# One chunk-only step less at the start, and small operations of the norm and the exponents on other engines

### Which function is being tuned?

```python
x = x + attention(layernorm(x), ctx, ctx)    # 32 query heads, 8 key/value heads, D = 16
h = layernorm(x)
gate = mx_linear(h, w_gate)                  # q_act(h) @ q_w(w_gate).T, w_gate (2048, 512)
up = mx_linear(h, w_up)
x = x + mx_linear(silu(gate) * up, w_down)

def quantize_mx(x):                          # per block of 32 along the last axis
    e = floor(log2(max(abs(block)))) - 2
    return round_and_clip(block / 2**e) * 2**e
```

### What does the change do?

The first batch is taken up one step later against the loop (FIRST goes from -10 to -9), and so the weights, which begin with the first step, come one step later against the attention. The exponents of the weights have four buffers, not three. The inverse of the shared exponent of the activations is a subtraction on GpSimd in all steps before LONE, where it was a multiply-add on VectorE. For batches 0 and 7 the variance plus epsilon and the shift of the second norm are computed on VectorE, and GpSimd keeps the power alone. The residual of the feed-forward network is added by VectorE straight from PSUM for tiles that end at step STEPS or later, no longer only from LONE on. ScalarE starts a weight load at the head of a step, not after that step's absolute value. At one step of the end ScalarE computes a normalised tile before its Silu.

```diff
@@ -68,8 +68,8 @@
 LAG_FFN = LAG_LN2 + 3
 LAG_DOWN = LAG_FFN + 2
 STEPS = B * KV
-DELAYS = (6, 5, 0, 0, 2, 2, 2, 2)
-Q_OFFSETS = ((6, 7, 8), (5, 6, 7), (0, 3, 4), (0, 3, 4), (3, 4, 7), (3, 4, 7), (3, 4, 7), (3, 4, 7))
+DELAYS = (7, 5, 0, 0, 2, 2, 2, 2)
+Q_OFFSETS = ((7, 8, 9), (5, 6, 7), (0, 3, 4), (0, 3, 4), (3, 4, 7), (3, 4, 7), (3, 4, 7), (3, 4, 7))
 FIRST = LAG_STATS + DELAYS[0]
 LAST = STEPS + LAG_DOWN + 2
 LONE = STEPS + LAG_EXP
@@ -78,6 +78,7 @@
              {"y": LONE + 5, "max": LONE + 5, "y8": LONE + 5, "yq": LONE + 6, "h": LONE + 7})
 W_STEPS = range(FIRST, FIRST + 24)
 LATE = 2
+SHORT = (0, B - 1)
 DOWN_SCALE = -32.0
 
 
@@ -153,9 +154,10 @@
         late_x = xr[:, B - LATE:B].rearrange("p b c e -> p (b c e)")
         wnat = [late_x[:, CH * i:CH * i + CH] for i in range(2)] + [sb("wspare", [P, CH], F32)[:, :]]
         winv = [sb(f"winv{i}", [P, WB], F32) for i in range(2)]
-        wexp = [sb(f"wexp{i}", [P, WB], F32) for i in range(3)]
+        wexp = [sb(f"wexp{i}", [P, WB], F32) for i in range(4)]
         wmax = sb("wmax", [P, WB], F32)
         wtop = sb("wtop", [P, WB], F32)
+        utop = sb("utop", [P, NBK], F32)
 
         scores_ps = [ps(f"scores{i}", [P, 2 * S]) for i in range(3)]
         gate_ps = ps("gate_ps", [P, IB])
@@ -326,7 +328,7 @@
 
         def by_vector(v):
 
-            return v + LAG_DOWN + 1 >= LONE
+            return v + LAG_DOWN + 1 >= STEPS
 
         def chunk(s, lag):
 
@@ -474,12 +476,18 @@
             pool.wait_ge(va_one, 1)
             pool.wait_ge(half_set, 1)
             gp.memset(wtop[:, :].bitcast(U32), (254 + 2) << 23).then_inc(top_set, 1)
-            pool.wait_ge(top_set, 1)
+            gp.memset(utop[:, :].bitcast(U32), (254 - 4) << 23).then_inc(top_set, 1)
+            pool.wait_ge(top_set, 2)
 
             def scale_u(s):
 
                 v = stage(s, LAG_FFN + 1)
                 if v is not None and v < STEPS - 1:
+                    if s < LONE:
+                        pool.wait_ge(u_exped, v + 1)
+                        pool.wait_ge(u8_done, v)
+                        gp.tensor_tensor(u_inv[:, :].bitcast(U32), utop[:, :].bitcast(U32), u_exp[v % 2][:, :].bitcast(U32),
+                                         ALU.subtract).then_inc(u_inved, 1)
                     pool.wait_ge(u_inved, v + 1)
                     pool.wait_ge(u8c_done, v)
                     gp.tensor_tensor(blocks(u8), blocks(u[v % 2]), spread(u_inv[:, :]), ALU.mult, saturate=False).then_inc(u8_done, 1)
@@ -488,6 +496,11 @@
 
                 t = norm(s, "y8")
                 if t is not None:
+                    if t < NC * (B - 1):
+                        pool.wait_ge(y_exped, t + 1)
+                        pool.wait_ge(y8_done, t)
+                        gp.tensor_tensor(y_inv[:, :].bitcast(U32), utop[:, :].bitcast(U32), y_exp[:, :].bitcast(U32),
+                                         ALU.subtract).then_inc(y_inved, 1)
                     pool.wait_ge(y_inved, t + 1)
                     pool.wait_ge(y8c_done, t)
                     gp.tensor_tensor(blocks(y8), blocks(y), spread(y_inv[:, :]), ALU.mult, saturate=False).then_inc(y8_done, 1)
@@ -495,7 +508,11 @@
             def second_scale(s):
 
                 b = second_stats(s)
-                if b is not None:
+                if b in SHORT:
+                    pool.wait_ge(l2_veps, b + 1)
+                    pool.wait_ge(l2_done, NC * b)
+                    gp.tensor_tensor(rstd2[:, :], veps2[:, :], neghalf[:, :], ALU.pow).then_inc(l2_rstd, 1)
+                elif b is not None:
                     pool.wait_ge(l2_aggr, NC * (b + 1))
                     gp.tensor_scalar(veps2[:, :], meanvar2[:, :, 1], EPS, None, ALU.add).then_inc(l2_veps, 1)
                     pool.wait_ge(l2_veps, b + 1)
@@ -558,7 +575,7 @@
                     pool.wait_ge(w_exp, n + 1)
                     if n >= 2:
                         pool.wait_ge(w_norm, n - 1)
-                    gp.tensor_tensor(winv[n % 2][:, :].bitcast(U32), wtop[:, :].bitcast(U32), wexp[n % 3][:, :].bitcast(U32),
+                    gp.tensor_tensor(winv[n % 2][:, :].bitcast(U32), wtop[:, :].bitcast(U32), wexp[n % 4][:, :].bitcast(U32),
                                      ALU.subtract).then_inc(w_inv, 1)
                     pool.wait_ge(w_inv, n + 1)
                     if n >= 2:
@@ -567,7 +584,7 @@
                 n = chunk(s, 2)
                 if n is not None:
                     pool.wait_ge(w_clipped, n + 1)
-                    gp.tensor_tensor(blocks(wq[n % 3]), blocks(wq[n % 3]), spread(wexp[n % 3][:, :]), ALU.mult).then_inc(w_scaledback, 1)
+                    gp.tensor_tensor(blocks(wq[n % 3]), blocks(wq[n % 3]), spread(wexp[n % 4][:, :]), ALU.mult).then_inc(w_scaledback, 1)
                 second_scale(s)
                 restore_u(s)
                 add_down(stage(s, LAG_DOWN + 2))
@@ -591,7 +608,6 @@
                 add_heads(uses[1])
                 restore_y(s)
                 restore_u(s)
-                add_down(stage(s, LAG_DOWN + 2))
                 scale_y(s)
                 second_scale(s)
 
@@ -710,9 +726,6 @@
                     if n >= 1:
                         act.wait_ge(w_rounded, n)
                     sc.activation(wabs[:, :], wy[n % 2], ACT.Abs, scale=MAG).then_inc(w_abs, 1)
-                    if n + 3 < NCHUNK:
-                        act.wait_ge(w_max, n + 1)
-                        load_weights(n + 3)
 
             for n in range(3):
                 load_weights(n)
@@ -723,6 +736,11 @@
                               ACT.Copy, scale=0.0, bias=1.0).then_inc(k_ones, 1)
             for s in range(FIRST, LONE):
                 uses = extra_uses(s)
+                n = chunk(s, 1)
+                if n is not None and n + 3 < NCHUNK:
+                    act.wait_ge(w_norm, n + 1)
+                    act.wait_ge(w_max, n + 1)
+                    load_weights(n + 3)
                 exps(s, 0)
                 copy_down(s)
                 tanh_gate(s)
@@ -777,8 +795,11 @@
                                       ACT.Copy).then_inc(va_set, 1)
             for s in range(LONE, LAST):
                 attended(s)
+                if s == LATE_NORM[0]["y"]:
+                    normalise(s)
                 silu_gate(s)
-                normalise(s)
+                if s != LATE_NORM[0]["y"]:
+                    normalise(s)
                 copy_h(s)
                 copy_u(s)
 
@@ -838,9 +859,9 @@
                 n = chunk(s, 0)
                 if n is not None:
                     dve.wait_ge(w_max, n + 1)
-                    if n >= 3:
-                        dve.wait_ge(w_scaledback, n - 2)
-                    exponent(wexp[n % 3][:, :], wmax[:, :]).then_inc(w_exp, 1)
+                    if n >= 4:
+                        dve.wait_ge(w_scaledback, n - 3)
+                    exponent(wexp[n % 4][:, :], wmax[:, :]).then_inc(w_exp, 1)
 
             def weights_add(s):
                 n = chunk(s, 1)
@@ -904,13 +925,14 @@
                     dve.wait_ge(uq_done, vb - 1)
                     exponent(u_exp[vb % 2][:, :], late_max).then_inc(u_kept, 1)
 
-            def inverse_u(s):
-
-                vb = stage(s, LAG_FFN + 1)
-                if vb is not None:
-                    dve.wait_ge(u_exped, vb + 1)
-                    dve.wait_ge(u8_done, vb)
-                    inverse(u_inv[:, :], u_exp[vb % 2][:, :], 4).then_inc(u_inved, 1)
+            def add_residual(s):
+
+                v = stage(s, LAG_DOWN + 1)
+                if v is not None and v % NB == NB - 1 and by_vector(v):
+                    xt = xr[:, v // NB // NC, v // NB % NC]
+                    dve.wait_ge(down_done, v + 1)
+                    dve.wait_ge(out_done, v // NB)
+                    ve.scalar_tensor_tensor(xt, down_ps, DOWN_SCALE, xt, ALU.mult, ALU.add).then_inc(out_done, 1)
 
             def second_stats_rows(s):
 
@@ -930,6 +952,19 @@
                     for c in range(NC):
                         dve.wait_ge(l2_stats, NC * bs + c + 1)
                         ve.bn_aggr(meanvar2[:, c], stats2[:, c]).then_inc(l2_aggr, 1)
+                    if bs in SHORT:
+                        dve.wait_ge(l2_aggr, NC * (bs + 1))
+                        dve.wait_ge(l2_rstd, bs)
+                        ve.tensor_scalar(veps2[:, :], meanvar2[:, :, 1], EPS, None, ALU.add).then_inc(l2_veps, 1)
+
+            def second_shift(s):
+
+                bs = second_stats(s)
+                if bs in SHORT:
+                    dve.wait_ge(l2_aggr, NC * (bs + 1))
+                    dve.wait_ge(l2_rstd, bs + 1)
+                    dve.wait_ge(l2_done, NC * bs)
+                    ve.scalar_tensor_tensor(shift2[:, :], meanvar2[:, :, 0], -1.0, rstd2[:, :], ALU.mult, ALU.mult).then_inc(l2_shift, NC)
 
             def multiply_gate(s):
 
@@ -977,19 +1012,12 @@
                     dve.wait_ge(yq_done, t)
                     exponent(y_exp[:, :], y_max[:, :]).then_inc(y_exped, 1)
 
-            def inverse_y(t):
-
```

(18 more changed lines are left out.)

### What did one profiled run look like?

The page is one execution under the profiler, slowest core; times in us unless marked ns, Lnnn a source line. Parts: engine busy times, 40 slices in busy tenths (PEclk is TensorE's granted clock), DMA queues, the critical chain, the costliest instruction groups (busy, mean ns, idle before and its releaser), DMA issues.

```text
span 547.8 us, 10593 instructions
## 1 busy us (share of the span) xinstructions
PE 453.9 (83%) x3306; PEld 237.7 (43%) x3360; DVE 481.5 (88%) x961; ACT 363.3 (66%) x665; POOL 342.0 (62%) x416
## 2 busy tenths in 40 slices
PE   0525466768788999999999999999999999898995
PEld 0213233334344554555455555555554545443442
DVE  5888999999988999889899999899989897667775
ACT  7647546687877867786787668776766676774342
POOL 6888676767543556656646655565556656557773
PEclk9999655888899999999999999999999999999899
DMA  6399579671937633691549082808455000000001
GB/s 239 132 202 256 145 147 127 198 175 40 90 87 94 60 29 93 108 83 27 118 84 108 4 136 50 83 4 151 47 63 60 20 3 22 20 2 21 20 19 40
DMA packets 62263, 46.70 MB, mean 85 GB/s; under 512 B 4096, under 2 KB 52992, under 8 KB 62208
## 3 DMA queue, kind: packets, MB, share of 16 engines
q1 hardware_dynamic: 54800, 32.52, 39.3%
q10 hardware_dynamic: 7408, 13.50, 8.1%
HBM read 33.55 MB, written 12.06 MB: 83 GB/s over the span
## 4 chain that ended last, share of the span: by engine, by line
PE 40%; DVE 19%; issue 16%; POOL 13%; ACT 4%; DMA 3%; POOLq 0%; DVEq 0%; ACTq 0%
PE wabs L1181 7%; PE wabs L1252 6%; PE up_ps L1238 6%; PE scores L1120 5%; DVE nm L814 5%; PE scores L1101 5%; POOL ffn L514 4%; PE gate_ps L1203 4%; DVE ffn L859 3%; DVE wmax L790 3%; POOL ffn L485 2%; DMA xr<-in_L_ffn_w_up 2%; DVE ffn L851 2%; PE abank L1152 2%; POOL ffn L493 2%
## 5 line engine op out<-in xcount | busy, mean ns | idle before, releaser
L814 DVE TENSOR_REDUCE nm<-scores 128x2 f32<-128x512 f32 x256 | 173.5, 684 | 15.6 <-PE scores L1101 14.8
L615 ACT ACTIVATE pt<-scores 128x512 f32<-128x512 f32 x256 | 151.9, 598 | 47.4 <-PE scores L1120 45.7
L1101 PE MATMUL scores<-kT,qT 96*128 96x256 bf16 x512 | 104.5, 289 | 17.8 <-DVE nm L814 9.8
L485 POOL TENSOR_TENSOR ffn<-ffn,u_inv 128x512 fp8e4<-128x512 f32 x63 | 66.1, 1049 | 80.5 <-DVE u_inv L800 80.4
L1120 PE MATMUL scores<-qT,kT 99*128 99x512 bf16 x256 | 100.1, 395 | 11.3 <-DVE nm L814 10.6
L514 POOL TENSOR_TENSOR ffn<-ffn,u_exp 128x512 bf16<-128x512 fp8e4 x63 | 66.0, 1047 | 28.4 <-DVE ffn L873 25.8
L1101 PEld LDWEIGHTS scores<-kT,qT 96*128 96x128 bf16 x512 | 48.1, 102 | 67.0 <-ACT pt L615 16.5
L1252 PE MATMUL wabs<-wT,ffn 128*128 128x512 bf16 x242 | 64.3, 383 | 3.3 <-ACT ffn L685 2.3
L1238 PE MATMUL up_ps<-wT,ffn 128*128 128x512 bf16 x232 | 62.7, 383 | 2.3 <-DVE ffn L961 1.0
L1203 PE MATMUL gate_ps<-wT,ffn 128*128 128x512 bf16 x246 | 63.9, 378 | 0.5
L1181 PE MATMUL wabs<-pt,va 128*32 128x256 f32 x880 | 58.9, 384 | 4.8 <-ACT ffn L685 2.4
(11 more groups left out here) (96 smaller groups left out, 814.7 us busy)
## 6 DMA issues: line engine op xcount, KB each, us to landing
qT<-q_scratch SPq DMA_DIRECT2D x96, 128.0 KB, 6.3
q_scratch<-qTs SPq DMA_DIRECT2D x8, 960.0 KB, 5.7
xr<-in_x SPq DMA_DIRECT2D x8, 512.0 KB, 7.1
out<-xr SPq DMA_DIRECT2D x16, 256.0 KB, 2.8
xr<-in_L_ffn_w_gate ACTq DMA_DIRECT2D x6, 512.0 KB, 4.2
kT<-q_scratch SPq DMA_DIRECT2D x48, 64.0 KB, 6.7
xr<-in_L_ffn_w_up ACTq DMA_DIRECT2D x5, 512.0 KB, 4.5
xr<-in_L_ffn_w_down ACTq DMA_DIRECT2D x5, 512.0 KB, 4.8
```

The source lines that it names most:

```text
L485: gp.tensor_tensor(blocks(u8), blocks(u[v % 2]), spread(u_inv[:, :]), ALU.mult, saturate=False).then_inc(u8_done, 1)
L615: sc.activation(pt[g % 2][:, tc, hp * 512:hp * 512 + 512], s_bank["exp", 4 * g + n][:, :], ACT.Exp, scale=float(D) ** -0.5).then_inc(exp_d ...
L814: ve.tensor_reduce(nm[:, b % 2, c, h:h + 2], scores, AX.X, ALU.max, negate=True).then_inc(max_done, 1)
L1101: last = te.matmul(s_bank["max", 4 * g + n][:, j * S:j * S + S], qT[b % 2][0:KROWS, G * kv + 2 * hp + j, c * P:c * P + P], kT[b % 3][0:KRO ...
```

### How long did it take before?

| what | value |
|---|---|
| time, median of 3 runs | 549.53 us (547.21 to 551.63) |
| the profiled execution's own time | 549.76 us |
| its span | 547.8 us |
| TensorE busy | 453.9 us, 83% |
| VectorE busy | 481.5 us, 88% |
| ScalarE busy | 363.3 us, 66% |
| GpSimd busy | 342.0 us, 62% |
| 20 to 40 us | VectorE 17.63, GpSimd 17.85 of 20 us; DMA share 0.86 |
| 80 to 100 us | VectorE 19.86, TensorE 14.72 of 20 us; granted clock 0.56; DMA share 0.99 |
| 240 to 280 us | TensorE 38.95, VectorE 36.94, GpSimd 24.63 of 40 us; granted clock 1.00 |
| 500 to 520 us | TensorE 16.52, VectorE 14.95, GpSimd 16.11 of 20 us |

### Faster or slower?

The edit hardly moved the run time (+0.33%).

The changed kernel takes 552.25 us (median of 20 runs, 550.58 to 554.47), the kernel before in the same 20 rounds 550.50 us (547.21 to 552.77). The ratio is 1.0033, 95% interval 1.0017 to 1.0049: a third of a per cent slower. The profiled execution after took 551.2 us with a span of 549.4 us; before it was 549.76 and 547.8.

A forecast was written before the change was run, and what follows sets the result against it. VectorE was taken to set the pace from first scores to last weight chunk, TensorE from 160 us on. Gains 3.5 + 1.0 + 0.5 + 2.0 + 0.5 = 7.5 us from 549.5, less 0.8 allowed: 542.8 us, range 538.5 to 548.5.

The forecast's parts named there:

- it costs 1.12 us there: Steps with attention: adding a weight chunk lengthens one from 5.21 to 6.33 us, so 1.12 us.
- The price of a chunk-only step: At the start: a step with a weight chunk and no attention lasts 4.58 us; one fewer, net 3.5 us less.
- other waits: Whole kernel: 0.8 us allowed for gains that meet other waits.
- The fourth exponent buffer: First steps: VectorE's 0.55 us wait for GpSimd's rescaling in each of three steps goes; 1.0 us counted.
- The load wait: Before the first scores: earlier issue shortens the 1.48 us weight-load wait by 0.5 us at most, given back to first queries.
- The middle: Middle steps, TensorE the limit: inverses (174 ns each) move from VectorE to GpSimd, about 0.5 us gained.
- The end: End chain: residual add and small norm operations on VectorE gain 2.0 us, ScalarE's sooner norm 0.5 us.
- The strongest way to the other side: Colliding transfers make scores wait 5 us, GpSimd's inverses delay 50 middle steps by 0.1 us each: 552 us; no separate chance.
- within 1%: Whole kernel: time within 1% of before, chance 0.37; faster by over 1% 0.56, slower by over 1% 0.07.

### Why was the prediction wrong?

**The main cause.** Starting the attention one step earlier gained nothing, because VectorE is the limit from the first scores until the last weight chunk is done (in steps 0 to 12 of the kernel before it was idle for 0.8 of 86.8 us), and a chunk takes the same work of it wherever it lies: one maximum of 1.21 us, an exponent of 0.18, two passes of 1.22 and a clip of 0.42, 4.25 us in all. Taking away one of the ten steps that held a chunk and no attention brought the first scores forward by 4.26 us (51.81 to 47.55), but pushed the last chunk onto steps 14 to 16. In steps 13 to 16 VectorE had had only 3.08 us of room in 22.67. With that edit alone, VectorE's busy time up to step 17 was 145.5 us against 145.8 before, its idle time 15.9 against 15.5, and step 17 began at 161.34 against 161.29: the whole head start had been given back. Alone the edit made the kernel 0.28% slower, about 1.5 us (ratio 1.0028, 1.0007 to 1.0049). With it and the last chunk's VectorE work cut to 32 of 1024 columns the kernel was 0.47% faster than before (0.9953, 0.9933 to 0.9973), though that chunk's loads, copies, transposes and waits were all still there. That pair shows that it is VectorE's work on the last chunk that takes the gain away.

The lengths of the stretch in which it happens, one trace of each kernel, us:

| kernel | steps 13 to 16 | steps 17 and 18 |
|---|---|---|
| before | 22.67 | 10.61 |
| one chunk-only step less, no other edit | 25.40 | 11.46 |
| the same, last chunk light on VectorE | 22.66 | 11.03 |
| the same, last chunk left out | 21.35 | 10.61 |
| changed | 28.53 | 10.94 |
| changed, batch 0's norm on GpSimd as before | 25.41 | 11.45 |
| changed, with ten chunk-only steps | 23.67 | 10.49 |

**The step of the forecast that failed: "it costs 1.12 us there."** The price of a chunk beside the attention was taken as the length of a step with both, 6.33 us, less that of a later step with attention alone, 5.21 us. It measured 3.8 us (0.69%: the ratio was 1.0028 with the edit alone, and 0.9959 with the last chunk left out as well). The two steps compared were of different kinds. In the later steps VectorE was idle for a good part (2.76 of the 10.61 us of steps 17 and 18), and the chain of work ran through ScalarE and TensorE; in steps 13 and 14 it was idle for 1.11 of 12.63 us. A chunk's work is also spread over three steps on VectorE, and so the step that lost its chunk was not the only one that changed. The price of a chunk-only step, forecast as 4.58 us, was 2.3 us by medians (ratio 0.9959 of the kernel with nine such steps and 23 chunks; the interval leaves 0.8 to 3.7 us). So the net of this term was 1.5 us lost by itself, not 3.5 us gained.

The whole forecast was 7.5 us of gain, before 0.8 us was allowed for other waits, and 1.8 us were lost, 9.3 us apart. Of these 5.0 us are this term. The other edits, forecast at 4.0 us, gave 1.8 us when the ten chunk-only steps were kept, which is 2.2 us more. The last 2.1 us come only when both are together: beside the other edits the missing step costs 3.6 us, not 1.5.

**What the forecast did not see behind that.** A chunk's own VectorE work explains why nothing was gained, but not the 1.5 us lost. These fit what the last chunk does on the other engines in later steps. With the edit alone, batch 0's second norm comes behind the last chunk's rescaling on GpSimd, and ScalarE waits 1.07 us for it in step 17, where it had not waited; and the chunk's copy on ScalarE, 1.02 us, stands in step 18 between the copy of the heads and the exponentials, 1.18 us where 0.30 us had been. The first row maximum of step 17 was 0.05 us late, that of step 18 0.90, and those from step 21 on 1.8 us, to the end. From step 17 to step 21 that is 1.74 us lost; with the last chunk light on VectorE it was 1.30 us, with the last chunk left out 0.00. This part is read from one trace of each kernel, and no run moved the copy or the rescaling alone.

**The fourth exponent buffer: 1.0 us forecast, 0.0 to 0.7 us in the traces.** The wait for GpSimd's rescaling went (0.55 us in each of three steps), but the exponent then ran beside that rescaling and took 0.46, 0.46 and 0.93 us in place of 0.18. It was held, not freed. With ten chunk-only steps the exponents up to the first scores and the idle time before them are 3.37 + 0.35 us with four buffers and 1.81 + 1.91 us before, 3.72 us in both:

```profile
L816 DVE TENSOR_SCALAR wexp<-wmax 128x32 uint32<-128x32 uint32 x10 | 3.4, 337 | 0.3
```

```profile
L795 DVE TENSOR_SCALAR wexp<-wmax 128x32 uint32<-128x32 uint32 x10 | 1.8, 182 | 1.9 <-POOL ffn L570 1.7
```

With nine such steps the sums are 3.24 us in the changed kernel and 3.90 us with the missing step alone:

```profile
L816 DVE TENSOR_SCALAR wexp<-wmax 128x32 uint32<-128x32 uint32 x9 | 2.9, 325 | 0.3
```

```profile
L795 DVE TENSOR_SCALAR wexp<-wmax 128x32 uint32<-128x32 uint32 x9 | 1.6, 181 | 2.3 <-POOL ffn L570 2.1
```

The first scores can't show that difference, since they wait for something else, as follows.

**The load wait: given back to the queries, which is what happened.** The forecast counted at most 0.5 us for the weight load and gave it back to the first queries, so that its sum has nothing for it. The wait of 1.48 us for a weight load is gone and one of 1.47 us for the first scores is there. The same is seen in all six kernels with nine chunk-only steps: VectorE waits 0.71 to 2.98 us for the first scores, and TensorE's wait in front of them is ended by the DMA that brings the keys and queries back from DRAM (`kT<-q_scratch`). With ten such steps VectorE did not wait there. The first scores lie between 47.55 and 49.27 us in the six, so the head start of a single trace is known to some 1.7 us. This step of the forecast was right.

**The middle: 0.5 us forecast, about 1.4 us in the traces.** Between step 19 and the last exponentials the changed kernel catches up from about 3.7 to 2.28 us. All four kernels with the small edits do so, by 1.4 to 1.5 us; the three without them do not, by no more than 0.1 us. Which of the small moves does it was not tried.

**The end: 2.5 us forecast, 0.7 us in the trace, and not all of it from the edits.** From the last exponentials to the end the four kernels with the edits catch up by 0.73 to 0.74 us, but the three without them by 0.09, 0.33 and 0.41 us too. The residual add of 1.27 us, the variance and the shifts did leave GpSimd at the last norm (the add at 500.09 us in the chain before has no counterpart), but the chain turned into waits for VectorE. In GpSimd's timeline after:

```profile
501.05 1.05 POOL L531 TENSOR_TENSOR ffn<-ffn,u_exp 128x512 bf16<-128x512 fp8e4 x1 [0.36 <-DVE ffn L894]
502.67 0.70 POOL L514 TENSOR_TENSOR rstd<-veps,neghalf 128x2 f32<-128x2 f32 x1 [0.57 <-DVE veps L958]
504.84 1.05 POOL L493 TENSOR_TENSOR ffn<-ffn,u_inv 128x512 fp8e4<-128x512 f32 x1 [1.47 <-DVE u_inv L821]
```

From the first of these to the last it is 3.79 us; before, the same two operations began at 499.04 and 502.98 us, 3.94 us apart. Two microseconds of work off GpSimd shortened that stretch by 0.15 us, since the shift now stands in VectorE's order in front of the next tile's exponent, and waits there for the power. Reading only which operations leave an engine gave the sum; what they stood beside was not read.

**The hold in step 16: a real cost that the forecast lacked, and not the main one.** Batch 0's variance step, moved to VectorE, took 1.45 us beside GpSimd's rescaling of the last chunk, TensorE stood idle for 2.36 us meanwhile, and its granted clock fell to 0.50, 1.2 GHz, from 160 to 166 us. With batch 0's norm put back on GpSimd the clock stayed at 1.00, steps 13 to 16 were 3.12 us shorter in the trace, and the kernel took 551.16 us, ratio 1.0012 (0.9980 to 1.0044): about 1 us of the 1.8, within the noise. The hold needs both edits at once: with ten chunk-only steps the same variance step took 0.17 us. It may explain why the missing step costs 3.6 us beside the other edits (1.0033 against 0.9967) and 1.5 alone; the intervals are too wide to call that shown.

**The strongest way to the other side was named wrongly.** It was 552 us, by transfers that collide until the first scores wait 5 us, and by GpSimd's inverses that delay each of 50 steps by 0.1 us. The time was indeed 552.25 us, but by another road, and the agreement is luck. The first scores waited 1.47 us in the trace and still came 4.26 us earlier than before, and in the middle the kernel caught up by 1.4 us where 5 us were to be lost. The chance given to within 1% was 0.37, and the time lay outside the range of 538.5 to 548.5 us. The other edits, without the missing step, measured 549.43 us, ratio 0.9967 (0.9939 to 0.9994): they carried a gain of 1.8 us which the step took away.

### What carries over to other kernels?

Before paying for a shorter start, sum the limiting engine's busy and idle time from the first instruction to the point where it stops being the limit. A change of the order gains only what it takes out of the idle time; here a head start of 4.26 us at the first scores left the idle time at 15.3 us, 15.5 before, and was no gain. The price of a piece of work in another place is that engine's own time for it, as long as the engine is the limit there, and the difference of two steps gives it only if both have the same limit. When a wait for GpSimd is taken away on VectorE, look whether the operation can then finish beside GpSimd's, or is held by it just as long.

### What did the runs show of the hardware?

A small VectorE operation can be held until a running GpSimd operation ends. A tensor_scalar of 128 x 2 took 1.45 us beside a 1.91 us tensor_tensor on GpSimd and ended 0.02 us after it; with the order changed a scalar_tensor_tensor of 128 x 2 took 1.69 us in the same way; the exponents of 128 x 32 took 0.46 and 0.93 us and ended 0.04 us after GpSimd's rescaling, 0.18 us with no such neighbour. Row maxima from PSUM kept their 0.68 us. The Trainium skill, page "GPSIMD Engine Reference", section "8. Key points", says that GpSimd shares its SBUF interfaces with VectorE and contends with VectorE's instructions in a 2-port mode or with two SBUF inputs. The trace agrees for the scalar_tensor_tensor, which has two SBUF inputs; for the tensor_scalars it does not show the mode. In all these cases the delay lasted to the end of the GpSimd operation.

TensorE's clock did not matter in the steps in which VectorE was busy almost throughout. From step 0 to step 6 the granted clock was 0.59 in the kernel before, and 1.00 in the run with nine chunk-only steps and 23 chunks, in this window:

```profile
48.22:94.48 46.26, 30.36 (x145) 16.78 (x146) 45.54 (x67) 25.46 (x39) 31.28 (x30) 1.00 0.83 163
```

The stretch took 46.03 us at 0.59 and 46.26 us at 1.00, with VectorE busy for 45.54 us in both. This can't be said of the whole kernel: the ten of 31 executions before that had a mean granted clock of 0.98 or more took 548.1 us in the median, the others 551.28. Which of the two is the cause was not tried.
